# Edges of pair 1 on one engine, row factors in a later pair, and two column scores between the masks

### Which function is being tuned?

```python
h = x @ W.T + b_W                                 # x is 8192 x 128
e = (h @ a1)[:, None] + (h @ a2)[None, :] + b_a[0]
e = jnp.where(e > 0, e, 0.2 * e)
scores = jnp.where(adj > 0, e, -9e15)             # adj is 8192 x 8192, int32
h_prime = softmax(scores, axis=1) @ h
out = layernorm(x + h_prime)                      # over the 128 features, eps 1e-5
```

### What does the change do?

Pair 1 is no longer shared: VectorE makes all its edges, and ScalarE none. The three small operations of `row_factors` move from the end of pair 7 to the end of pair 24, and the exponential that reads their result moves on ScalarE from pair 16 to pair 26. And of the column scores that belong to a pair, the first two are made between the positive and the negative masks of the pair, and only the others after the products. Pairs 1 to 6 and 8 and 9 have four scores each, pair 7 has none, and from pair 10 to pair 21 each has two.

```diff
@@ EARLY_PAIRS = 8
+WITHIN = 2
...
         def on_scalar(p):
             if p < EARLY_PAIRS:
-                return p > 0
+                return p > 1
             return p % 4 > 0
...
-                if p == 4 * PPG:
+                if p == 6 * PPG + 2:
                     act.wait_ge(u_arg, 2)
                     nc.scalar.activation(u[:], s1_col[:, 2:4, :], ACT.Exp).then_inc(u_exp, 1)
...
                     positive(p, whole).then_inc(pos_done, 1)
                     if EARLY_PAIRS <= p < PAIRS - 1:
                         edges(p + 1)
+                    column_scores(SCORES_AT[p][:WITHIN])
                     dve.wait_ge(pos_done, p + 1)
                     negative(p, whole).then_inc(neg_done, 1)
                 if p in LOW_AT:
                     low_parts(LOW_AT[p])
                 if p in PRODUCT_AT:
                     product(PRODUCT_AT[p])
-                column_scores(SCORES_AT[p])
+                column_scores(SCORES_AT[p][WITHIN if p > 0 else 0:])
                 if p < EARLY_PAIRS:
                     edges(p + 1)
-                if p == PPG + 3:
+                if p == 6 * PPG:
                     row_factors()
```

### What did one profiled run look like?

The page is one execution under the profiler, slowest core; times in us unless marked ns, Lnnn a source line. Parts: engine busy times, 40 slices in busy tenths (PEclk is TensorE's granted clock), DMA queues, the critical chain, the costliest instruction groups (busy, mean ns, idle before and its releaser), DMA issues.

```text
span 152.2 us, 4188 instructions; the slowest of 8 cores (150.9 to 152.2 us)
## 1 busy us (share of the span) xinstructions
PE 135.3 (89%) x1612; PEld 123.4 (81%) x1612; DVE 135.0 (89%) x369; ACT 125.7 (83%) x167; POOL 8.9 (6%) x25
## 2 busy tenths in 40 slices
PE   4799986979999599999999999999999999999710
PEld 1688875978889499899999999999999999999500
DVE  6488699999999999999999999999999896599950
ACT  3097997977977999989999999999999996257720
POOL 2000200102020002000200020030000000000000
PEclk9999999999999999999999999999999999999975
DMA  7599999999999999999999999999999910001120
GB/s 103 126 316 346 319 283 332 311 333 326 325 335 301 342 316 317 324 329 340 323 315 316 368 327 329 340 325 329 323 321 337 310 47 0 4 2 34 35 72 14
DMA packets 7512, 38.82 MB, mean 255 GB/s; under 512 B 832, under 2 KB 2112, under 8 KB 3520
## 3 DMA queue, kind: packets, MB, share of 16 engines
q1 hardware_dynamic: 7488, 38.51, 78.6%
HBM read 37.98 MB, written 0.52 MB: 253 GB/s over the span
## 4 chain that ended last, share of the span: by engine, by line
PE 44%; DVE 20%; issue 3%; ACT 1%; DVEq 0%; ACTq 0%
PE psum L520 23%; PE psum L518 21%; DVE masks L726 2%; DVE edge L721 2%; DVE high L839 2%; DVE masks L731 2%; DVE scrap L640 2%; DVE y L860 2%; DVE num L846 2%; DVE prod L666 2%; DVE stats L865 1%; DVE parts L689 1%; DVE mv L875 1%; DVE rden L851 1%; DVE mv L870 1%
## 5 line engine op out<-in xcount | busy, mean ns | idle before, releaser
L518 PE MATMUL psum<-parts,masks 128*128 128x258 f16 x512 | 118.3, 272 | 5.7 <-DVE masks L731 3.3
L520 PE MATMUL psum<-parts,masks 128*128 128x129 f16 x1024 | 118.4, 221 | 0.0
L520 PEld LDWEIGHTS psum<-parts,masks 128*128 128x128 fp8e4 x1024 | 99.8, 97 | 6.8
L346 ACT ACTIVATE sign<-s_row,s_neg 128x1024 int8<-128x1024 f32 x63 | 68.5, 1135 | 0.0
L518 PEld LDWEIGHTS psum<-parts,masks 128*128 128x128 fp8e4 x512 | 50.3, 98 | 7.8 <-DVE masks L731 4.4
L364 ACT ACTIVATE edge<-adj_ring 128x1024 int8<-128x1024 int32 x25 | 26.1, 1042 | 1.0 <-DMA adj_ring<-adj_t 1.0
L726 DVE SCALAR_TENSOR_TENSOR masks<-edge,sign 128x512 uint32<-128x512 uint32 (+1 forms) x33 | 22.3, 675 | 3.7 <-ACT edge L364 3.1
L721 DVE TENSOR_SCALAR edge<-adj_ring 128x1024 uint8<-128x1024 int32 (+1 forms) x31 | 24.5, 789 | 0.0
L731 DVE SCALAR_TENSOR_TENSOR masks<-edge,masks 128x512 uint32<-128x512 uint32 (+1 forms) x33 | 22.1, 669 | 0.3
L666 DVE TENSOR_TENSOR prod<-x_all,vk 128x1032 f32<-128x1032 f32 (+1 forms) x17 | 19.7, 1164 | 0.1
L689 DVE SCALAR_TENSOR_TENSOR parts<-prod,parts 128x1032 f16<-128x1032 f32 (+1 forms) x17 | 19.8, 1162 | 0.0
(11 more groups left out here) (87 smaller groups left out, 69.7 us busy)
## 6 DMA issues: line engine op xcount, KB each, us to landing
adj_ring<-adj_t SPq DMA_DIRECT2D x31, 1024.0 KB, 25.3
x_all<-x_groups SPq DMA_DIRECT2D x7, 516.0 KB, 26.2
adj_ring<-adj_t SPq DMA_DIRECT2D x2, 512.0 KB, 8.6
x_all<-x_groups SPq DMA_DIRECT2D x2, 258.0 KB, 5.3
out<-o SPq DMA_DIRECT2D x8, 64.0 KB, 1.5
par<-params SPq DMA_DIRECT2D x1, 128.0 KB, 24.2
par<-params SPq DMA_DIRECT2D x1, 66.0 KB, 2.0
```

The costliest lines, as they stand in the source:

```text
L346: nc.scalar.activation(sign[:, p % SIGN_RING, k * R:(k + 1) * R], s1_row[:], ACT.Sign, bias=s2_neg[:, t:t + 1], scale=-1.0).then_inc(sign_ ...
L518: nc.tensor.matmul(acc_pos(b), mask(0), part(0, 0, PARTS), start=(t == 0), stop=(t == TILES - 1), skip_group_check=True)
L520: last = nc.tensor.matmul(acc_neg(b), mask(1), part(1, lo, lo + DA), start=False, stop=(t == TILES - 1 and lo > 0), skip_group_check=True)
```

### How long did it take before?

| what | value |
|---|---|
| time, median of 3 runs | 152.81 us (152.71 to 152.85) |
| the profiled execution | 154.05 us; its span on the slowest core 152.2 us, on the eight cores 150.9 to 152.2 |
| busy over the span | TensorE 135.3 us (89%), VectorE 135.0 (89%), ScalarE 125.7 (83%), GpSimd 8.9 (6%) |
| 20 to 24 us | TensorE 3.68 of 4.00 us busy, VectorE 3.88, ScalarE 4.00 |
| 24 to 28 us | TensorE 2.81 of 4.00 us busy, VectorE 3.88, ScalarE 3.24 |
| 40 to 56 us | TensorE 13.65 of 16.00 us busy, VectorE 15.71, ScalarE 14.30 |
| 72 to 120 us | TensorE 48.00 of 48.00 us busy, VectorE 47.91 |
| TensorE waits for the masks of L731 | 3.3 us in all, 6 times, the longest 1.8 |
| TensorE waits for the low parts of L689 | 2.3 us in all, 2 times, the longest 1.5 |
| the chain of waits | VectorE until 62.86 us, TensorE from 62.91 to 130.39, then the closing work |

### Did it help?

Change in run time: +0.49%.

The changed kernel took 153.59 us (median of 6 runs, 153.04 to 154.01), the kernel before 152.83 us on the same chip (152.41 to 153.14, 6 runs): ratio 1.0049, 95% interval 1.0035 to 1.0063. It is 0.76 us slower; 151.5 us was forecast.

What follows compares the result with a forecast made beforehand. VectorE was taken to set the pace up to 62.9 us, then a full TensorE; 0.76 + 0.86 + 0.18 - 0.43 = 1.37 us earlier at pair 11 turns 152.81 into about 151.5 us, range 151.0 to 152.3.

Steps and rivals of the forecast that it cites:

- 1.80 us of gains: Up to pair 11: 0.76 us from pair 1, 0.86 from scores between masks, 0.18 from row factors, before subtracting 0.43.
- From there to 130 us TensorE is full: After TensorE's last wait, for pair 11's negative masks: the kernel ends earlier by what those masks come earlier, 1.37 us.
- VectorE sets the pace up to 62.9 us: Start to 62.9 us: VectorE has no idle time but one wait, and TensorE waits for its masks.
- Pair 1: gain 0.76 us: Pair 1: VectorE's 1.38 us wait goes, its edges grow from 0.69 to 1.22 us, plus about 0.1 before the masks.
- Scores between the masks fill a pause of 0.14 us: Pairs 1 to 6: two scores fill the pause between positive and negative mask, gaining 0.86 us; nothing more from pair 8.
- Row factors moved out of pair 7: gain 0.18 us: Edges of pair 8 to its masks: 1.49 us becomes about 1.31; in pair 24 the row factors cost nothing.
- Two scores put each negative mask from pair 8 on 0.43 us later: Two scores of 0.21 us precede each negative mask; edges fill pair 11's pause anyway, so its mask loses 0.43 us.
- The way to the other side, 153.2 us: Pair 1's wait only moves, pauses return as waits for ScalarE, later negative masks remain; any slowdown had chance 0.04.

### Why was the forecast wrong?

The forecast was 151.5 us, faster by 1.3 us; the kernel took 153.59 us and is 0.76 us slower than before. The main cause is the part that puts two column scores between the positive and negative masks from pair 8 on. Made alone on the kernel before, it gave 1.0051 (1.0025 to 1.0076), the same as the whole change. And with the loads of x groups 6 to 8 (rows of x for later tiles) issued one pair later, so that pair 10's adjacency no longer lands late, the changed kernel is at 1.0026 (1.0008 to 1.0045) with this part and at 0.9958 (0.9943 to 0.9972) without it.

It works in two ways. **First, TensorE's clock.** The scores lengthen TensorE's stand-still before pair 8 from 1.76 to 2.01 us. In some cores its granted clock then falls from 1.00 to 0.50 (2.4 to 1.2 GHz) for 3.4 us. In two kernels with this wait of 2.01 us (all data loaded with x groups later, and half of the loads left out), 6 of 16 cores had it, and each closed 1.06 us late; since the slowest core counts, one of eight can be enough. With seven matmuls of zeros in the pause, and nothing else changed, the ratio fell from 1.0049 to 1.0018: by this estimate, over two chips, 0.47 of the 0.76 us. A count over all timed runs points the same way. In the changed kernel 6 of 48 cores had a mean granted clock of 0.953 or less, with the pause filled 0 of 96, in the kernel before, timed beside that one, 0 of 184 (on another chip 4 of 232); with only the scores from pair 8 on put between the masks it was 26 of 96, and in three kernels with those scores back behind the products 2, 0 and 0 of 96. The count is low, as such a mean marks only some of the halved cores (2 of 3 in one profiled execution, 2 of 5 in another). It does not sort the changed kernel's own executions well: the three with a core at 0.953 or less took 153.57 to 154.01 us, the three without 153.04 to 153.72. The profiled one had no core with a halved clock there, and it is the fastest of the six.

**Second, the masks themselves.** Each negative mask is 0.43 us later. This was in the forecast, but set against 1.80 us of gains that mostly did not arrive. Between the forecast (1.3 us faster) and the measurement (0.76 slower) lie 2.1 us; if the clock is 0.47 of them, some 1.6 us are missing gains (an estimate). So the missing gains are the larger error of the forecast, and the new scores are why the kernel is slower and not merely the same.

Point by point:

- *"From there to 130 us TensorE is full, so the kernel ends earlier by what those masks come earlier."* This step failed. It took TensorE's own speed as given. From pair 11's masks to the closing work it is 67.57 to 67.91 us in 67 of the 68 profiled cores whose clock stays up (68.38 in the other), but 68.6 us in 8 of the 12 whose clock falls.
- *VectorE sets the pace up to 62.9 us.* This was the second step that failed, and the larger. It was read in the slowest core, where VectorE had no wait but one. There pair 10's adjacency had landed 1.06 us before its edges, and in four of the other cores 0.02 to 0.09 us before. So there was next to nothing to gain beyond it. The profile before shows a DMA share near 1.0 up to 120 us, which was the warning; the forecast left the landings out. With the early pairs' gains alone, VectorE waited up to 1.42 us for pair 10 and the kernel was no faster (1.0027, 1.0000 to 1.0055). With the x loads moved behind that pair as well, the same gains brought 0.9958 (0.9943 to 0.9972), which is 0.64 us of the 1.80 forecast.
- *Pair 1: gain 0.76 us, as VectorE no longer waits for ScalarE's half of the edges.* This term failed: in the mean of the cores nothing was gained. From the first mask to the positive mask of pair 1 it is 3.61 us now in every core, where it was 3.94 us in the core of the page, but 3.5 us in the mean of the eight. VectorE's wait for ScalarE was 1.38 us in that core alone; where it showed in the others it was 0.6 to 1.2 us. And a pause of 0.52 us stands behind the new full edges, where I put 0.1. From the start of its edges to the positive mask VectorE now needs 1.75 us, before 1.20 to 2.07; the means of three profiled executions with shared edges are 1.31, 1.48 and 1.73. Where VectorE waited for TensorE's row scores just before (0.5 to 0.8 us, 9 of 56 profiled cores with this pair 1), ScalarE's half had come for nothing, and the longer edges are all cost: 1.75 us against 1.20. With pair 1 and the row factors changed alone the ratio was 1.0015 (0.9983 to 1.0046).
- *Scores between the masks fill a pause of 0.14 us in each of six early pairs.* Right in mechanism: in cores with no other wait, the distance from pair 1's negative masks to pair 7's fell from 25.95 to 24.91 us. Of these 1.04 us, 0.43 are only that pair 7 has no scores; 0.61 over five pairs is 0.12 each.
- *Row factors moved out of pair 7: gain 0.18 us.* Right: from the edges of pair 8 to its masks 1.49 us became 1.31. In pair 24 they cost nothing: the stretch from pair 11's masks to the closing work is unchanged.
- *Two scores put each negative mask from pair 8 on 0.43 us later.* Right: from the landing of pair 10 to the end of pair 11's masks it is 9.46 us, against 9.04.
- *The way to the other side, 153.2 us, if pair 1's wait only moves and the pauses come back:* near in time, and half of the reason: the later masks did remain as a cost, and part of pair 1's wait came back as the 0.52 us. That VectorE's gains would be lost to the loads, and that the longer pause would touch the clock, it did not name.

The Trainium skill, page "TensorE: Matmul & The Clock Gate", section "What's actually happening", says that a gate lets through half or all of the clock's pulses, by how busy the array has been lately, and nothing between. The traces agree: within a spell the granted clock is 0.50 or 1.00, and the values between stand only where a stretch mixes the two. It also says that the place of the switch varies from run to run, since the hardware's count does not start with the kernel. That fits cores with the same pause of 2.01 us of which some lost the clock and some did not; what decides it in one core no run here shows.

What stays open: the changed kernel without scores from pair 8 on was slower than before in its median by 0.3%, with an interval that begins at no difference. The landings account for a gain that is lost, not for a loss; pair 1 can be a loss (0.02 to 0.44 us by these means), but what it costs at the end of the kernel no run shows by itself. In its profiled execution one core got pair 4's adjacency only at 31.0 us, where the other seven had it at 27.8 to 29.0. Whether the change makes such a core likelier was not tried.

### What carries over to other kernels?

Work on the engine that sets the pace is worth only as much as the data are early: look up when the transfers land beside when they are wanted, in every core, before a sum of durations is believed. A reordering that saves time on one engine but makes another stand still longer in one place can cost that other engine its clock, and with eight cores and the slowest one counted, a chance of one in four per core (6 of 24 here) would touch nine executions in ten, were the cores independent of each other (an estimate). Read a wait in all cores, not only in the page's: the one read here was the largest of eight, and in the two cores that waited for TensorE just before, ScalarE's half of the work was free.

### What was not expected of the hardware?

- TensorE's granted clock fell to half for 3.4 us after a stand-still of 1.93 us (1 core of 1), of 2.01 us (6 of 24) and of 2.18 to 2.45 us (5 of 8). After 1.75 or 1.76 us it did in none of 16 cores, and after 1.58 to 1.72 us in none of 23. In 4 of the 12 cores with such a spell the closing work began at most 0.16 us late.
- Behind the edges of pair 1, VectorE starts the next instruction 0.52 us late when nothing else is late, in every core of the changed kernel; three cores of the kernel before show 0.51 or 0.52 us at the same place, with half the edges. At pair 8 the same pair of instructions has 0.09 us. What it waits for is not shown.
- GpSimd's scaling of the column factors took 1,098 ns in the mean in the core of the page of the changed kernel (945 to 1,213 over its cores), 580 ns before (580 to 729). With only the scores from pair 8 on put between the masks it took 911 to 1,028. No wait for it shows on VectorE: its products, which read the result, stood idle for 0.1 us in all.
